# A graph network on one core: a half's edge sums put ahead of the tile's transposes and products in layer 0, and in the last round of layer 2 x3's transpose behind the fourth half's sums with its projection one group later

**Trace summary.** How to read it: one execution, slowest core, us unless ns; L and a number is a source line. 1 busy time by engine, 2 the same in 40 slices (tenths; PEclk the granted TensorE clock), 3 DMA queues, 4 the chain that set the end, 5 groups by cost and what they waited for, 6 DMA issues and landing times. The chain is left out here.

```text
span 10438.4 us, 153670 instructions
## 1 busy us (share of the span) xinstructions
PE 6050.5 (58%) x34176; PEld 5099.6 (49%) x34177; DVE 5555.6 (53%) x13829; ACT 2368.0 (23%) x6727; POOL 7688.4 (74%) x7913
## 2 busy tenths in 40 slices
PE   0000005444344447775777577767777677779998
PEld 0000003333233336664666466656666566668887
DVE  9994304444344435553555355535555455556666
ACT  1000001111233301111111111111111133336665
POOL 5777777777777777777777777777777766667776
PEclk9999996777555579997999799978998899989999
DMA  2000012222222223332333233323333333322223
GB/s 68 2 2 2 12 42 75 75 74 68 73 59 58 58 76 109 108 109 80 109 108 109 80 109 108 108 81 107 108 109 91 95 94 91 90 66 64 62 64 54
DMA packets 403418, 797.45 MB, mean 76 GB/s; under 512 B 145741, under 2 KB 226610, under 8 KB 402459
## 3 DMA queue, kind: packets, MB, share of 16 engines
q0 software_dynamic: 315136, 680.42, 23.8%
q10 hardware_dynamic: 58500, 64.01, 2.1%
q1 hardware_dynamic: 29461, 49.78, 1.5%
HBM read 703.92 MB, written 89.78 MB: 76 GB/s over the span
## 5 line engine op out<-in xcount | busy, mean ns | idle before, releaser
L715 POOL DMA_INDIRECT rows<-state_table,rec x3920 | 3837.4, 979 | 1359.7 <-issue 1173.0
L778 PE MATMUL l_prod<-rows,onehot 128*125 x11648 | 3045.5, 416 | 2847.2 <-SPq L727 2044.0
L802 DVE TENSOR_TENSOR agg<-agg,l_prod 125x256 f32 (+2 forms) x5824 | 2234.2, 384 | 3524.4 <-PE l_prod L778 2667.7
L778 PEld LDWEIGHTS l_prod<-rows,onehot 128*125 128x125 f32 x11648 | 2264.8, 228 | 3405.3 <-issue 3154.6
L784 DVE TENSOR_TENSOR onehot<-iota_row,rec 128x500 f32<-128x500 f32 x1465 | 986.8, 674 | 82.0 <-PEq L114 82.0
L314 POOL DMA_INDIRECT slots_table<-rec_stage,row_stage x784 | 768.5, 980 | 308.3 <-issue 246.7
L1727 POOL DMA_INDIRECT l_gathered<-xcol_table,l_slots x832 | 797.1, 958 | 264.4 <-issue 251.4
L715 POOL DMA_INDIRECT rows<-in_x_dram,rec x784 | 756.4, 965 | 277.1 <-issue 229.5
L715 POOL DMA_INDIRECT rows<-rel_table,rec x784 | 756.9, 965 | 248.0 <-issue 238.6
L1314 PE MATMUL l_rh<-state,w_hh_t 128*128 x4000 | 627.5, 294 | 1.8 <-ACT l_ng L1452 1.8
L1314 PEld LDWEIGHTS l_rh<-state,w_hh_t 128*128 128x128 f32 x4000 | 587.6, 213 | 17.7 <-ACT l_ng L1452 3.4
(11 more groups left out here) (323 smaller groups left out, 8738.1 us busy)
## 6 DMA issues: line engine op xcount, KB each, us to landing
rows<-state_table,rec POOLq DMA_INDIRECT x3920
rel_table<-l_relrow ACTq DMA_DIRECT2D x50, 500.0 KB
state_table<-l_row ACTq DMA_DIRECT2D x200, 125.0 KB
slots_table<-rec_stage,row_stage POOLq DMA_INDIRECT x1120, 2.1
l_gathered<-xcol_table,l_slots POOLq DMA_INDIRECT x832
rows<-in_x_dram,rec POOLq DMA_INDIRECT x784
rows<-rel_table,rec POOLq DMA_INDIRECT x784
slots_table<-fill SPq DMA_DIRECT2D x8, 936.0 KB
```

The costliest lines, as they stand in the source:

```text
L715: pool.indirect_dma_start(out=K["rows"][:, r, 0:width], out_offset=None, in_=table, in_offset=bass.IndirectOffsetOnAxis(ap=K["rec"][:, c, ...
L778: last = pe.matmul(p[0:LANES, 0:width], K["onehot"][:, h % ONEHOTS, k, :], rows[:, bass.ds(at[k], width)], start=True, stop=True)
L802: dve.tensor_tensor(into, into, of, ALU.add).then_inc(S.added, 1)
```

**Starting point.**

| what | value |
|---|---|
| median of 3 runs | 10440.35 us (10436.05 to 10442.25) |
| the profiled execution, its own time | 10440.14 us |
| its span in the profile | 10438.4 us |
| busy: POOL, PE, DVE, ACT | 7688.4, 6050.5, 5555.6, 2368.0 us |
| mean granted TensorE clock | 0.859 of full speed |
| layer 0: first gather to last gather | 1535.8 to 2567.7 us |
| last round of layer 2: its gathers | 784 that end at 9272.5 us |

**Reference program.**

```python
# layer 0
summed = segment_sum(x[src], dst); mean = summed / maximum(cnt, 1)[:, None]
out = mean @ W_l + b_l + x @ W_r;  out = out / maximum(norm(out), 1e-12)
# layer 1: relational products  hw = x @ weight[r], gathered by (type, src), weighted, summed by dst
# layer 2: five rounds of a gated unit, then a two-layer MLP
m = h @ W[l]; agg = segment_sum(m[src], dst)
gi, gh = agg @ w_ih.T + b_ih, h @ w_hh.T + b_hh
r, z = sigmoid(ir + hr), sigmoid(iz + hz); ng = tanh(in_ + r * hn); h = (1 - z) * ng + z * h
y = relu(relu(concat([h, x]) @ l0_w.T + l0_b) @ l1_w.T + l1_b)
# layer 3: an MLP on every edge over x[row], x[col] and attributes, summed by row, then an MLP on nodes
```

**Patch.** In layer 0 PE sums half n before the tile's steps of the same n. In the last round the transpose of x3 moves from ahead of half 3's sums to behind them, and the projection moves to n = 1 of the next group, with ACT's copies, one more table load (`slot_col1`) and its transfer. A last turn is added for the last tile's projection (`tail=1`), and two semaphores start at 16.

```diff
@@ layer0, tensor @@
                     for n in range(4):
+                        if turn.chunks():
+                            sum_half(nc, pe, K, S, prod, turn, 4 * b + n, D + 2)
                         if n == 1 and back is not None:
                             pe.wait_ge(x1_ok, turn.place(b, 1) + 1)
...
-                        if turn.chunks():
-                            sum_half(nc, pe, K, S, prod, turn, 4 * b + n, D + 2)
@@ layer2, tensor, last_body @@
                     for n in range(4):
-                        if n == 3 and back is not None:
-                            pe.wait_ge(x3_ok, turn.place_in_round(b, 1) + 1)
-                            if now is not None:
-                                pe.wait_ge(xt_ok, turn.place_in_round(b) + 1)
-                            pe.transpose(x3t_ps[:, 0:LANES], x3[:, 1 - odd, :], K["ident"][0:LANES, 0:LANES])\
-                                .then_inc(x3t_ps_ok, 1)
                         if turn.chunks():
                             sum_half(nc, pe, K, S, prod, turn, 4 * b + n, STATE, LAST)
...
-                            if turn.has(b, 2):
-                                pe.wait_ge(proj_ok, turn.place_in_round(b, 1))
+                            if turn.has(b, 3):
+                                pe.wait_ge(proj_ok, turn.place_in_round(b, 2))
...
+                        if n == 1 and turn.has(b, 2):
+                            pe.wait_ge(x3t_ok, turn.place_in_round(b, 2) + 1)
                             v = x3t[:, 0:LANES]
                             pe.matmul(proj_ps[0:LANES, 0, :], v, w_edge[:, 0, :], start=True, stop=False)
...
+                        if n == 3 and back is not None:
+                            pe.wait_ge(x3_ok, turn.place_in_round(b, 1) + 1)
+                            if now is not None:
+                                pe.wait_ge(xt_ok, turn.place_in_round(b) + 1)
+                            pe.transpose(x3t_ps[:, 0:LANES], x3[:, 1 - odd, :], K["ident"][0:LANES, 0:LANES])\
+                                .then_inc(x3t_ps_ok, 1)
@@ layer2, scalar, last_body: n == 1, behind the deviation; the same steps are gone from n == 3 @@
+                        if n == 1 and turn.has(b, 2):
+                            place = turn.place_in_round(b, 2)
+                            old = numbers_of(nc, act, ACTE, K["slot_col1"], place, 1, (TILES - 1) * SLOT)[0]
+                            tile = numbers_of(nc, act, ACTE, K["slot_tile1"], place, 1, TILES - 1)[0]
+                            act.wait_ge(proj_ps_ok, place + 1)
+                            act.wait_ge(col_out[odd], (turn.i + (b - 3)) * 16 + 16)
+                            act.copy(colrow[:, odd, :], proj_ps[0:LANES, 1, :])
+                            act.copy(K["agg"][0:LANES, bass.ds(old, D)], proj_ps[0:LANES, 0, :]).then_inc(proj_ok, 1)
+                            act.wait_ge(proj_ok, place + 1)
+                            act.dma_start(...)
```

More of the change, by code:

```diff
@@ L657, in column, with turns @@
         return bass.ds(self.i * RING + r, n)
-def turns(eng, rnd, body, rounds=1):
+def turns(eng, rnd, body, rounds=1, tail=0):
     for i in range(3):
@@ L666, in turns @@
     body(Turn(eng, rnd, TURNS - 1, rounds))
-    body(Turn(eng, rnd, TURNS, rounds))
+    for i in range(TURNS, TURNS + 1 + tail):
+        body(Turn(eng, rnd, i, rounds))
 def numbers_of(nc, eng, kind, table, at, n, high):
@@ L1294, in _ @@
             for q in range(2):
-                sp.wait_ge(col_out[q], STORED)
+                sp.wait_ge(col_out[q], STORED + 16)
         @block.gpsimd
@@ L1409, in last_body @@
                             last.then_inc(y_ps_ok, 1)
+                        if n == 1 and turn.has(b, 2):
+                            pe.wait_ge(x3t_ok, turn.place_in_round(b, 2) + 1)
+                            v = x3t[:, 0:LANES]
+                            pe.matmul(proj_ps[0:LANES, 0, :], v, w_edge[:, 0, :], start=True, stop=False)
+                            pe.matmul(proj_ps[0:LANES, 0, :], K["ones"][0:1, 0:LANES], b_edge[:],
+                                      start=False, stop=True)
+                            pe.matmul(proj_ps[0:LANES, 1, :], v, w_edge[:, 1, :], start=True, stop=True)\
+                                .then_inc(proj_ps_ok, 1)
                         if n == 2 and now is not None:
@@ L1419, in last_body @@
                         if n == 3 and back is not None:
[L1420 to L1426, removed]
+                            pe.wait_ge(x3_ok, turn.place_in_round(b, 1) + 1)
[3 more added lines that the diff above has]
+                                .then_inc(x3t_ps_ok, 1)
                         if now is not None:
                             gates(turn, n, b, now, LAST)
-            turns(pe, LAST, last_body, rounds)
+            turns(pe, LAST, last_body, rounds, tail=1)
         @block.scalar
@@ L1519, in last_body @@
                             norm.deviation(act, K, turn.place_in_round(b, 1))
+                        if n == 1 and turn.has(b, 2):
[7 more added lines that the diff above has]
+                            act.wait_ge(proj_ok, place + 1)
+                            act.dma_start(col_rows[:, bass.ds(tile, 1), :].rearrange("p t f -> p (t f)"),
+                                          colrow[:, odd, :]).then_inc(col_out[odd], 16)
                         if n == 1 and turn.has(b, -1):
@@ L1533, in last_body @@
                             act.copy(K["agg"][0:LANES, bass.ds(back + WIDE, D)], x3[:, 1 - odd, :]).then_inc(x3_kept, 1)
[L1534 to L1543, removed]
             combine(LAST)
-            turns(act, LAST, last_body, rounds)
+            turns(act, LAST, last_body, rounds, tail=1)
         @block.vector
@@ L1586, in _ @@
             dve.sem_inc(stored[1], 16)
+            dve.sem_inc(col_out[0], 16)
+            dve.sem_inc(col_out[1], 16)
             build_first(dve, K, S)
```

**After the run.** The kernel now needs 1.1% less time.

The changed kernel takes 10328.76 us (median of 4 runs, 10322.07 to 10335.81), against 10440.99 us for the kernel before (4 runs, 10436.05 to 10442.25). The ratio is 0.9893, with a 95% interval of 0.9876 to 0.9911. The profiled execution took 10325.21 us, with a span of 10323.5 us against 10438.4 us before.

What follows compares the result with a forecast made beforehand. POOL's gather chain was taken to set the stage ends, held by PE's late sums in layer 0 and the last round. 10440.1 - 44 (layer 0) - 62 (last round) = 10334 us; range 10285 to 10395.

Steps and rivals of the forecast that it cites:

- The likeliest case: Layer 0 and the last round both gain as worked out: 10285 to 10375 us, chance 0.58.
- Which stages, and that POOL's chain carries the gain to the end: PE's late sums hold POOL in layer 0 and the last round; an earlier last gather moves all that follows.
- Layer 0, 44 us: Layer 0: group falls from 20.5 to 17.9 us, under POOL's 19.0, so POOL's 47.6 us wait mostly goes: 44 us.
- my own lower bound: Layer 0: if late number loads put the group at 19.4 us, some 30 us gained.
- The rival in which layer 0 gains nothing: Late out product keeps layer 0's group at 20.5 us; only the last round's 62 us remain: 10378 us, chance 0.07.
- Last round, 62 us: Last round: group falls from 23.1 to 21.7 us over about 44 groups: 62 us gained.
- ACT's chain as I added it up: Last round: ACT's steps from gr to gz sum to 6.0 us, so gz starts 2.5 us later.
- The term of 1.2 us for the slow clock on hid: Last round: PE's clock may fall on hid and the gates' first products, costing 1.2 us a group.
- The rival of ACT's inserted steps: ACT's extra loads and transfer eat the last round's gain: group 22.7 to 23.5 us, time 10378 to 10400, chance 0.19.
- The rival by POOL's pace: Last round falls to POOL's pace, all but about 20 us of its waits gone: 10239 to 10285 us, chance 0.11.
- The table rule: Skill page's drain of about 1380 ns after ACT's table loads; it would erase the last round's gain; chance 0.02.
- Signs foretold: Profile signs in layer 0 and the last round, such as POOL's waits under 10 and near 110 us.

Runs made afterwards that it cites:

- e1: Layer 0's edit alone in the kernel before, both with one more register operation per number wait: 10421.61 us, 41.2 us less.
- e3: Changed kernel, both with the extra register operation; ACT's projection steps moved from second to fourth half in the last round: 10279.83 us, 67 us less.
- e5: Kernel before with the extra register operation, only layer 0's second half's sums moved ahead of the transposes: 10451.97 us, 23 us less.
- e6: Kernel before with the extra register operation, only layer 0's third half's sums moved ahead of the products: 10478.92 us, same within its interval.

**Why the prediction was right.**

The predicted 10334 us stands 5 us from the median and 9 from the profiled execution. The likeliest case came true: both stages gain, through the waits that were named. That the number is so near is in part luck. Layer 0 gave 3 us less than forecast, the last round 16 more, and the rounds between took 4 back; and inside both stages the group was not the one worked out.

- **Which stages, and that POOL's chain carries the gain to the end:** right. The barrier stayed 9.39 us, and the added turn costs nothing that the end of the stage shows: its last transfer is issued at 9228.14, 7.9 us ahead of layer 3's first gather (9.6 before), and that gather waits 10.83 us for its slots (11.15 before).
- **Layer 0, 44 us:** 41 measured, alone in e1 and in the stage. The wait vanished as said. But the 47.6 us of waits held 32 times 0.305 us of POOL's own issue, which stays when a wait goes; I took them as if nearly all could be won. The reason for the gain was off, too. I had the group at 17.9 us, under POOL's 19.0, and it came out at 19.4, above it. Half 2's add came where I had put it (4.47 us behind the tile's mean, 4.52 forecast). Half 3's came 11.84 us behind the mean and not 10.2. Of these 1.7 us, 0.8 are the out product: its copy came at 2242.74, 0.8 us later behind the mean than before, since the relation products ahead of it took 3.43 us in place of 2.58, at a granted clock of 0.55 (2238.2 to 2241.4) where it had been 0.73 (2266.6 to 2269.2). The other 0.9 is the long number load, 1.94 us of issue and not 1.06. At 19.4 us a group my own lower bound gave some 30 us. What made it 41 is the ring, which the forecast didn't count: 32 blocks are 40 us of POOL's work at 1.26 us a block, and a group that is some 0.3 us slower than POOL falls back by only about 15 us in 50 groups (an estimate from these paces). Before the change the ring did the same: POOL was first held at 2042 us, 500 us into the stage, when at 1.5 us a group the sums had fallen some 35 us behind. The rival in which layer 0 gains nothing rested on the late product. The product was late in part, and the ring covered it.

The relation products in all groups from 1700 to 2500, before and after:

```profile
L941 PE MATMUL l_rel_ps<-l_relw,l_x1t 128*125 128x512 f32 x156 | 100.4, 777 | 0.0
```

```profile
L944 PE MATMUL l_rel_ps<-l_relw,l_x1t 128*125 128x512 f32 x164 | 130.0, 940 | 0.0
```

- **Last round, 62 us:** 77.7 measured. ACT's chain as I added it up (gr, table load, copies, transfers, xt's copy, second table load: 6.0 us to gz) took 6.6. The projection's two number loads (0.28 us each, from 8846.4) did run beside the table load, at nothing, as assumed. The load of xs's number, which I had put at 0.4 (0.28 in the group before), took 0.91 us from 8849.0, and ACT waited 2.48 us for issue ahead of xt's copy. So hid came 2.15 us earlier and not 2.6. The term of 1.2 us for the slow clock on hid was mis-sized: of 2.15 us, 1.7 reached the group, so 0.4 to 0.5 us were lost elsewhere in it; in the group shown the granted clock was 1.00 from 8857.6 to 8860.0, with hid in it. The granted clock from 8300 to 9150 rose from 0.93 to 0.97 of full, where I had let it fall as much as before at another place:

```profile
8300.00:9150.00 850.00, 663.72 (x3903) 570.39 (x3904) 461.65 (x1178) 280.59 (x738) 543.73 (x567) 0.93 0.32 93
```

```profile
8300.00:9150.00 850.00, 670.44 (x4213) 584.78 (x4214) 499.98 (x1271) 295.84 (x791) 584.76 (x610) 0.97 0.35 100
```

- **The rival of ACT's inserted steps** named a real cost. (It said that gz ended with no slack; its second part began at 8869.59 and took 0.36, so it ended 0.4 us ahead of u at 8870.38.) It wasn't enough to eat the gain, but e3 shows that it took 67 us which the change could have had. The rival by POOL's pace is what e3 reaches: 1018.8 us for the round.
- **The table rule.** A table load of 1.28 us begins at 8850.93 and gz at 8852.22, so after the change too no drain stands between them. The figure of about 1380 ns from the Trainium skill, page "ScalarE: Activation LUTs", section "What ACT_TABLE_LOAD costs", is not seen here; with it gz would, by an estimate from that figure, have come some 2.8 us later still.
- **Signs foretold:** POOL's wait in layer 0 under 10 us (2.1), layer 1's first gather near 2618 (2620.80), `take` every 21 to 22 us (21.4), a stall of PE ahead of hid near 2 us (1.73), gz over 1 us behind nz (2.1), POOL's wait in the last round near 110 us (100.0): all seen. One was wrong: PE in layer 0 was to wait for rows that had not landed. It did so 13 times, all up to 1772 us and five of them in the stretch from 1700 to 2500; from then on it waits for DVE:

```profile
PE l_prod L779 <- DVE agg L803: 159.2, 77, 3.4
PE l_trs L929 <- DVE l_x L854: 158.9, 41, 4.8
PE l_prod L779 <- SPq L728: 21.5, 5, 5.7
```

The group's own path (19.4 us) is thus just behind POOL's pace, and a deep ring hides the difference over 50 groups. A much longer layer should show it; none was run.

**What to carry to other kernels.**

Put work that feeds a chain on another engine ahead of work that has to wait, and then follow the waiting work to its next reader. Here some 40% of what the last round could give (63 of 149 us, 1168.2 to 1018.8) still lay with two copies and a transfer in front of a gate. When two swaps shorten one engine's queue, price them together: one of them alone may only move the stall to the next wait of the same queue. A producer that runs ahead through a ring caps the gain at its own pace, and the ring also hides a consumer that is a little slower. So count the ring: multiply the difference of the two paces by the number of groups, and set it against what the ring holds.

**What the runs showed of the hardware.**

One register operation a half on the sequencers of TensorE and of SyncE cost 19.4 us together in a round of some 50 groups, 0.4 us a group, and nothing in layer 0 (1031.8 against 1032.9 us), where TensorE waited 7.5 us a group for VectorE anyway. Such an operation belongs in the sum where a sequencer has no slack. Loads of one or two numbers by a sequencer vary within one group: VectorE's took 342 to 1699 ns, ScalarE's 283 to 908 ns.

More work for TensorE in the same time did not bring a higher granted clock: in layer 0 it ran 1763 matmuls in 800 us before and 1860 after, and the mean clock went from 0.71 to 0.68 of full. Its busy time rose from 381 to 445 us, in part because of that clock. The same products of 512 columns took 777 ns a piece before, 940 after, 1072 in e5 (mean clock 0.64) and 667 in e6 (0.67). So the mean of a stage does not say which instructions the slow clock falls on: e6 has a lower mean than the kernel before and its products are faster. The stretches say that the clock differed, and no run here tells what decides it.
